# Late loads moved behind the last stack loads, and new positions for the attention steps

**Trace summary.** One profiled execution on the slowest core, in us unless ns is written; L12 is line 12 of the kernel. 1 busy time (PEld: TensorE's weight loads), 2 busy tenths in 40 slices (PEclk: granted clock), 3 DMA queues, 4 the chain that ended last, 5 costly groups with the idle time before them and its releaser, 6 DMA issues.

```text
span 257.6 us, 4450 instructions; the slowest of 8 cores (254.8 to 257.6 us)
## 1 busy us (share of the span) xinstructions
PE 224.1 (87%) x1590; PEld 185.3 (72%) x1590; DVE 197.8 (77%) x410; ACT 157.9 (61%) x446; POOL 74.6 (29%) x97
## 2 busy tenths in 40 slices
PE   0498494999879999899999999998997999999990
PEld 0383173777657777677797787777897999899990
DVE  2043637588889999999872379875899999999954
ACT  1010467687889998899784027866566498885100
POOL 5006300111211355741844054000000048193003
PEclk9999778699999999999999999999999999999997
DMA  6959859995781740000079940000089797000002
GB/s 104 371 147 220 179 197 178 269 391 193 183 180 66 166 82 4 0 4 0 4 234 299 291 156 1 0 3 0 3 247 296 215 305 245 0 0 3 0 1 81
DMA packets 10966, 34.27 MB, mean 133 GB/s; under 512 B 1600, under 2 KB 2624, under 8 KB 8640
## 3 DMA queue, kind: packets, MB, share of 16 engines
q1 hardware_dynamic: 10080, 31.17, 43.4%
q10 hardware_dynamic: 864, 2.82, 3.6%
HBM read 29.26 MB, written 4.72 MB: 132 GB/s over the span
## 4 chain that ended last, share of the span: by engine, by line
PE 39%; DVE 37%; DMA 12%; ACT 5%; issue 4%; POOL 2%; POOLq 0%; DVEq 0%; ACTq 0%
DMA qk_scr<-stage 8%; DVE neg_max L980 7%; PE psum L537 6%; DVE w_lo L1106 5%; PE psum L485 4%; DMA w_qk<-in_w_qk 4%; PE psum L512 3%; DVE h_hi L1098 3%; DVE max_run L1110 3%; DVE prob L1001 3%; PE psum L558 3%; DVE h_lo L1099 3%; PE psum L593 2%; DVE logits L1129 2%; DVE attn_t L986 1%
## 5 line engine op out<-in xcount | busy, mean ns | idle before, releaser
L759 ACT ACTIVATE prob<-psum,neg_max 128x512 f32<-128x512 f32 (+3 forms) x128 | 65.8, 536 | 8.8 <-DVE neg_max L980 8.4
L980 DVE TENSOR_REDUCE neg_max<-psum 128x1 f32<-128x384 f32 (+1 forms) x96 | 43.3, 498 | 6.4 <-PE psum L522 5.5
L512 PE MATMUL psum<-k_stack,q_stack 128*128 128x512 f32 (+3 forms) x128 | 41.1, 390 | 7.1 <-ACT prob L759 7.0
L537 PE MATMUL psum<-ident,prob 128*128 128x128 f32 x320 | 42.6, 273 | 0.8 <-POOL prob L859 0.8
L537 PEld LDWEIGHTS psum<-ident,prob 128*128 128x128 f32 x320 | 35.9, 142 | 1.8 <-issue 1.0
L512 PEld LDWEIGHTS psum<-k_stack,q_stack 128*128 128x128 f32 x128 | 22.1, 198 | 18.2 <-ACT prob L759 13.6
L859 POOL TENSOR_TENSOR prob<-prob,weight 128x128 f32<-128x128 f32 (+1 forms) x32 | 15.8, 514 | 66.3 <-DVE weight L995 66.0
L675 PE MATMUL psum<-slots_t,w 128*128 128x128 f32 x256 | 30.0, 275 | 0.9 <-ACT slots_t L803 0.9
L675 PEld LDWEIGHTS psum<-slots_t,w 128*128 128x128 f32 x256 | 29.3, 192 | 1.2 <-issue 1.1
L485 PE MATMUL psum<-x_t,w_qk 128*128 128x256 f32 x64 | 21.4, 465 | 9.8 <-DMA w_qk<-in_w_qk 9.8
L759 ACT ACTIVATION_READ_ACCUMULATOR prob<-psum,neg_max 128x1 f32 x128 | 27.4, 214 | 0.0
(11 more groups left out here) (141 smaller groups left out, 461.1 us busy)
## 6 DMA issues: line engine op xcount, KB each, us to landing
w<-in_w SPq DMA_DIRECT2D x16, 1024.0 KB, 9.0
qk_scr<-stage SPq DMA_DIRECT2D x16, 256.0 KB
q_stack<-qk_scr SPq DMA_DIRECT2D x8, 256.0 KB, 4.5
k_stack<-qk_scr SPq DMA_DIRECT2D x8, 256.0 KB, 5.4
slot_raw<-in_slot ACTq DMA_DIRECT2D x1, 1024.0 KB, 12.2
q_stack<-qk_scr SPq DMA_DIRECT2D x8, 128.0 KB, 4.9
k_stack<-qk_scr SPq DMA_DIRECT2D x8, 128.0 KB, 6.2
b_sb<-in_b SPq DMA_DIRECT2D x1, 1024.0 KB, 11.5
```

The costliest lines, as they stand in the source:

```text
L512: mm(s_bank(n)[:, col:col + KEYS[qt]], q_stack[hg % 2][:, branch, a % GH, P * qt:P * qt + P], k_stack[hg % 2][:, a % GH, 0:KEYS[qt]], star ...
L537: last = mm(t_bank(n)[:, col + P * (qt - j):col + P * (qt - j) + P], prob[a % P_SLOTS][:, branch, P_COL[qt] + P * j:P_COL[qt] + P * j + P] ...
L759: last = ac(prob[a % P_SLOTS][:, branch, P_COL[qt]:P_COL[qt] + KEYS[qt]], s_bank(n)[:, col:col + KEYS[qt]], ACT.Exp, scale=-1.0, bias=neg_ ...
L980: last = v.tensor_reduce(neg_max[:, a, branch, qt:qt + 1], s_bank(n)[:, col:col + KEYS[qt]], AX.X, ALU.min)
```

**Timings so far.**

| what | before |
|---|---|
| time, median of 3 runs | 259.85 us |
| time of the profiled execution | 259.53 us |
| its span on the slowest core | 257.6 us (254.8 to 257.6) |
| PE busy | 224.1 us (87%) |
| DVE busy | 197.8 us (77%) |
| ACT busy | 157.9 us (61%) |
| POOL busy | 74.6 us (29%) |
| share of the ending chain: PE, DVE, DMA, ACT | 39%, 37%, 12%, 5% |
| largest piece of that chain | DMA qk_scr<-stage 8% |

**Computes.**

```python
# attention, per sequence
Q, K, V = X @ Wq.T, X @ Wk.T, X @ Wv.T              # split into 16 heads; Q and K into two branches
A1, A2 = causal(Q1 @ K1.T / 4), causal(Q2 @ K2.T / 4)
O = (softmax(A1) - lam * softmax(A2)) @ V            # lam: one number per head
O = O / sqrt(mean(O * O) + 1e-5) * rms_scale * 0.2   # per head
x = layernorm(X + concat(O) @ Wo.T)
# feed-forward
logits = einsum(xn, sn)                              # xn, sn: rms-normed x and slot embeddings
slots = dispatch_softmax(logits).T @ xn
eo = gelu(slots @ w1 + b1) @ w2 + b2                 # 8 experts, 256 -> 1024 -> 256
out = layernorm(x + combine_softmax(logits) @ eo)
```

**Change tried.** The positions of the steps in the units are set anew: the projections of groups 2 and 3 begin at units 1, 5, 11 and 19 in place of 6, 11, 16 and 21, and within one of them QL stands about three units behind QH in place of one. The late loads are split: the three small constants stay behind group 1's stack loads, with a semaphore of their own, and w_o, x, the biases and the first expert's weights are issued behind group 3's stack loads. GpSimd's scaling of w_o moves from group 0's step MR to group 1's, behind that group's power. The waits follow the new semaphores.

```diff
--- before.py
+++ after.py
@@ -77,15 +77,15 @@
 
 
 
-HEAD_STEPS = (("CR", 0, 6.0), ("CW", 0, 8.5), ("CD", 0, 9.1), ("T", 0, 10.7), ("TE", 0, 11.2), ("T", 1, 11.4),
-              ("T", 2, 13.1), ("TE", 1, 14.3), ("TE", 2, 14.8))
-GROUP_STEPS = (("PW", 0, 29.8), ("PV", 0, 33.2), ("PV", 1, 37.5), ("PV", 3, 42.1), ("PV", 2, 44.5), ("OC", 0, 47.4),
-               ("OS", 0, 49.3), ("MS", 0, 50.1), ("MR", 0, 52.2), ("RW", 0, 55.9), ("RT", 0, 56.9), ("RX", 0, 59.4))
-QK_STEPS = (("Q0", 0.3), ("Q1", 1.3), ("Q2", 2.3), ("QK", 3.3), ("QH", 4.3), ("QL", 5.3))
-QK_FROM = {(2, 0): 6, (2, 1): 11, (3, 0): 16, (3, 1): 21}
+HEAD_STEPS = (("CR", 0, 6.4), ("CW", 0, 7.2), ("CD", 0, 9.3), ("T", 0, 10.9), ("T", 1, 11.2), ("TE", 0, 12.0),
+              ("T", 2, 13.3), ("TE", 1, 14.4), ("TE", 2, 14.9))
+GROUP_STEPS = (("PW", 0, 27.3), ("PV", 0, 31.8), ("PV", 1, 38.0), ("PV", 3, 41.6), ("PV", 2, 41.8), ("OC", 0, 47.7),
+               ("OS", 0, 49.2), ("MS", 0, 50.2), ("MR", 0, 52.3), ("RW", 0, 55.1), ("RT", 0, 56.4), ("RX", 0, 59.5))
+QK_STEPS = (("Q0", 0.7), ("Q1", 2.4), ("Q2", 2.6), ("QK", 4.1), ("QH", 5.0), ("QL", 7.9))
+QK_FROM = {(2, 0): 1, (2, 1): 5, (3, 0): 11, (3, 1): 19}
 OTHER_STEPS = (("LD", 0, 0, 2.5), ("LA", 0, 0, 4.5))
 
-LATE_PV = (("PW", 0, 67.1), ("PV", 0, 69.5), ("PV", 1, 72.7), ("PV", 3, 73.4), ("PV", 2, 73.5))
+LATE_PV = (("PW", 0, 69.6), ("PV", 0, 69.9), ("PV", 1, 72.6), ("PV", 3, 72.7), ("PV", 2, 72.9))
 
 
 
@@ -315,8 +315,8 @@
         def s_seq(h, u):
             return NU * h + u
 
-        (first_in, qk_in, v_in, mask_in, slot_in, lam_in_s, ident_in, late_in, b_in) = (sem(x) for x in (
-            "first_in qk_in v_in mask_in slot_in lam_in_s ident_in late_in b_in").split())
+        (first_in, qk_in, v_in, mask_in, slot_in, lam_in_s, ident_in, const_in, wo_in, x_in, b_in) = (sem(x) for x in (
+            "first_in qk_in v_in mask_in slot_in lam_in_s ident_in const_in wo_in x_in b_in").split())
         w_in = [sem(f"w_in{e}") for e in range(E)]
         (misc_ready, qk_hi, staged, scores_ready, masked, exp_done, trans_ready, o_ready, o_copied,
          o_squared, ms_ready, inv_ready, wide_ready, dve_chain, pool_chain, slot_squares, slot_norms,
@@ -440,14 +440,14 @@
                         for k in range(2):
                             load_stack(a, k)
                     if (a, b) == (1, 1):
-
-                        for dst, name, s in ((w_o, "w_o", late_in), (rms_col, "rms_col", late_in),
-                                             (head_mean, "head_mean", late_in), (x_res, "x", late_in),
-                                             (gamma, "gamma", late_in), (b1_sb, "b1", b_in), (b2_sb, "b2", b_in)):
-                            sp.dma_start(dst[:], t[name]).then_inc(s, 16)
-                        for e in range(W_EARLY):
-                            sp.dma_start(w1_sb[e][:], t["w1"][e]).then_inc(w_in[e], 16)
-                            sp.dma_start(w2_sb[e][:], t["w2"][e]).then_inc(w_in[e], 16)
+                        for dst, name in ((rms_col, "rms_col"), (head_mean, "head_mean"), (gamma, "gamma")):
+                            sp.dma_start(dst[:], t[name]).then_inc(const_in, 16)
+
+                for dst, name, s in ((w_o, "w_o", wo_in), (x_res, "x", x_in), (b1_sb, "b1", b_in), (b2_sb, "b2", b_in)):
+                    sp.dma_start(dst[:], t[name]).then_inc(s, 16)
+                for e in range(W_EARLY):
+                    sp.dma_start(w1_sb[e][:], t["w1"][e]).then_inc(w_in[e], 16)
+                    sp.dma_start(w2_sb[e][:], t["w2"][e]).then_inc(w_in[e], 16)
 
 
                 sp.wait_ge(scores_ready, NU * H)
@@ -565,7 +565,7 @@
 
                         pe.wait_ge(o_squared, a + 1)
                         if a == 0:
-                            pe.wait_ge(late_in, 16 * 5)
+                            pe.wait_ge(const_in, 16 * 3)
                         for qt in range(NT):
                             last = mm(misc_bank(n)[:, GH * qt:GH * qt + GH],
                                       o_sq[a % 2][:, P * qt:P * qt + P], head_mean[:], start=True, stop=True)
@@ -581,7 +581,7 @@
                     elif kind == "WR":
 
                         pe.wait_ge(exp_done, NU * H - S_BANKS + a + 1)
-                        pe.wait_ge(late_in, 16 * 5)
+                        pe.wait_ge(x_in, 16)
                         mm(psum[:, a, 0:D], ident[:], x_res[:, a, :], start=True, stop=False)
                     elif kind == "WO":
 
@@ -879,14 +879,15 @@
                         else:
                             g.tensor_tensor(lo, whole, hi.bitcast(F32), ALU.subtract).then_inc(sn_split, 1)
                     elif kind == "MR":
-                        if a == 0:
-
-                            pool.wait_ge(late_in, 16 * 5)
-                            g.tensor_scalar(w_o[:], w_o[:], rms_col[:, 0:1], 1.0 - LAMBDA_INIT, ALU.mult, ALU.mult)\
-                                .then_inc(wo_scaled, 1)
                         if a < HG - 1:
                             pool.wait_ge(ms_ready, a + 1)
                             g.tensor_tensor(inv_rms[:, a], mean_sq[:, a], minus_half, ALU.pow).then_inc(inv_ready, 1)
+                        if a == 1:
+
+                            pool.wait_ge(const_in, 16 * 3)
+                            pool.wait_ge(wo_in, 16)
+                            g.tensor_scalar(w_o[:], w_o[:], rms_col[:, 0:1], 1.0 - LAMBDA_INIT, ALU.mult, ALU.mult)\
+                                .then_inc(wo_scaled, 1)
 
 
                 for qt in range(NT):
```

**Effect.** The kernel now needs 3.7% less time.

The changed kernel takes 0.9626 of the time before (95% interval 0.9592 to 0.9661): 250.1 us beside 259.85, 9.7 us less. (The median of all six of its runs, 252.88 us, includes runs in which half of the chip had a lower clock; the ratio leaves those out.)

What follows compares the result with a forecast made beforehand. VectorE, idle about 6 us of 36 to 74 us mostly through waits for ScalarE's high halves, was the bound; 5.0 x 0.8 + 0.4 - 0.5, about 4 us less, gave 255.9 us, range 252.8 to 259.3 us.

Steps and rivals of the forecast that it cites:

- VectorE's wait for the high halves: Between 36 and 74 us, VectorE waits 5.0 us for ScalarE's high halves; 3.5 to 5 us of it should go.
- The move of the loads, priced at 0.4 us by ScalarE's wait: Late loads share the scratch store's queue; ScalarE stood still for it only 0.4 us, so moving them gains 0.4 us.
- Behind this stretch I expect the same pace: After the 36 to 74 us stretch, the pace was to stay unchanged, with no gain in the sum.
- 0.5 us taken back for the projecting work and the lowered clock: In the 36 to 74 us stretch, projecting work remains and the denser start may meet the lowered clock: about 0.5 us lost.
- The strongest way to the other side: Slow-clocked TensorE limits first heads, w_o scaling delays a late head's weights: 1 to 2 us lost; slower by over 0.3%: 0.11.

**Why the prediction named the right wait and was short by more than half.**

The main cause of the 9.7 us is one pair: the projections of groups 2 and 3 come earlier and with room behind them, and the late loads are out of the scratch stores' way. On the kernel before, the pair alone gave 0.9754 of the time, 6.4 us. Neither part does it by itself: the new positions alone made the kernel slower (1.0175, +4.5 us), the moved loads alone gave 1.4 us (0.9947). The other positions give the remaining 3.3 us, of which the weights' earlier step accounts for 2.2 us: with that step put back the kernel took 0.9712 (0.9662 to 0.9761) in place of 0.9626 (0.9592 to 0.9661), so the intervals just miss each other and the 2.2 us are known only roughly.

Added in this order the terms are: the moved loads 1.4 us for a forecast of 0.4, the projections' new positions 5.0 us for a forecast of 3.5 (4.0 for the waits less 0.5), and the other positions 3.3 us, for which the forecast had nothing. Over half of the missing 5.8 us is the term that was left out.

- **VectorE's wait for the high halves (ScalarE's share of a projected bank): right, on a condition.** The prediction said that 3.5 to 5 of VectorE's 5.0 us of waiting would go. None is left in the trace after, and with the loads already moved the new positions took the time from 0.9947 to 0.9754, which is 5.0 us. That this equals the waits is in part luck: the ends of the two intervals allow 2.9 to 7.1 us, and a higher TensorE clock, told below, may be in it.
- **The move of the loads, priced at 0.4 us by ScalarE's wait: this step failed.** The 0.4 us was what the order of before left exposed: ScalarE came to the store's buffer only when the store was nearly done. The move by itself measured 1.4 us (0.7 to 2.1 by its interval); where the part above 0.4 comes from was not followed. With group 3's first high half wanted 11 us earlier (53.2 us in place of 64.0), the same queue costs far more: with the loads put back into the changed kernel ScalarE waited 10.89 us for the store and the time rose to 1.007, 11.5 us above the changed kernel. The 5.0 us that the prediction took for the positions were to be had only with the move. The page "DMA: Bandwidth & Descriptors" of the Trainium skill says, in "Queues, rings and completion order", that each DMA engine takes one queue row's descriptors in ring order. The trace agrees: the store issued behind the loads needed 17.59 us and landed at 64.1 us, while with the loads moved away it had landed by 55.06 us at the latest, when the stack load that waits for it was issued.
- **"Behind this stretch I expect the same pace": this step failed, and it is the term left out of the sum, the largest miss.** The prediction priced none of the heads' own new positions. The weights' step CW moved from behind the maximum of a head's last-but-one unit to ahead of it; GpSimd starts its scaling at once, and VectorE runs one more maximum out of PSUM before its own. The steady head fell from 4.97 to 4.63 us, the 0.33 us that VectorE's first scaling saves (809 ns to 476). The prediction's own row showed VectorE busy in all of the 4.97 us; what it did not ask was whether each of those operations ran at its own speed. The page "SBUF — State Buffer" of the Trainium skill says, under "Who interferes with whom", that VectorE and GpSimd share one pair of SBUF ports and hold it exclusively. The trace agrees: GpSimd's operations of 400 and 612 ns lengthen the first VectorE scaling beside them and leave the second, which starts when they are done, at 407 to 414 ns. Where GpSimd went on with a cast of 803 ns, or with the scaling of w_o (1172 ns), the second took 760 or 1281 ns.
- **0.5 us taken back for the projecting work and the lowered clock: nothing was lost to the clock.** In the kernel before, TensorE was busy for 2.14 of the 5 us from 40 us on, and its clock then was 0.53 from 45 to 50 us, between its two levels of 1.2 and 2.4 GHz and close to the lower. After, it was busy for 3.82 us in the same place and the clock stayed at 1.00.
- **The strongest way to the other side: it happened only at the end and small.** The first heads did not become limited by TensorE. Late on, heads 12 to 15 did take 16.49 us between their GpSimd scalings in place of 14.71, 1.8 us more. The scaling of w_o, 1.12 us of GpSimd that now stands there, has a part in it: with the loads and this scaling moved and all positions as before the same heads took 15.42 us, 0.7 more, and with the projections' new positions alone, the scaling not moved, 14.71 again. The larger part goes with the weights' earlier step: with that step put back in the changed kernel they took 15.04 us. That step also moves the marks between which this is measured, so what it costs there stays open.

These windows of 5 us carry the point on the clock, for before, after, the loads alone and both parts (PE's busy time stands first behind the length, PEclk third from the end):

```profile
40.00:45.00 5.00, 2.14 (x10) 1.59 (x11) 3.45 (x11) 3.77 (x14) 0.00 (x0) 0.79 1.06 169
45.00:50.00 5.00, 5.00 (x17) 3.48 (x16) 3.40 (x9) 3.23 (x14) 0.97 (x2) 0.53 1.06 231
```

```profile
40.00:45.00 5.00, 3.82 (x19) 2.48 (x19) 3.45 (x12) 3.96 (x17) 0.90 (x2) 1.00 1.08 191
45.00:50.00 5.00, 4.66 (x33) 3.68 (x32) 4.71 (x12) 4.79 (x20) 1.04 (x3) 1.00 0.94 155
```

```profile
40.00:45.00 5.00, 2.07 (x10) 1.38 (x9) 3.45 (x11) 3.40 (x14) 0.00 (x0) 0.82 1.09 190
45.00:50.00 5.00, 5.00 (x17) 3.44 (x16) 3.76 (x9) 3.60 (x15) 0.97 (x2) 0.50 0.85 108
```

```profile
40.00:45.00 5.00, 4.22 (x20) 2.74 (x20) 3.83 (x12) 3.95 (x15) 0.84 (x2) 1.00 1.04 174
45.00:50.00 5.00, 4.66 (x33) 3.70 (x33) 4.84 (x13) 4.80 (x18) 0.16 (x2) 1.00 0.83 160
```

The dip goes with the late positions of the projections, not with the loads: it is there in the first and third pair and absent in the second and fourth. The other runs agree: with the projections alone put back in the changed kernel the clock was 0.63 and 0.68 in these two windows, and in the three other kernels with the early projections it was 1.00 in both. So the clock may be a part of what the positions gave; it was not separated from the waits.

What stays open: 1.1 us of the 3.3 (the other positions of the heads and groups) was not taken apart, and is not clear of the noise (0.9754 with an interval of 0.97 to 0.9808 beside 0.9712 with 0.9662 to 0.9761).

**What to carry to other kernels.**

A wait measured under one order of the work prices a transfer for that order alone: before moving its reader 11 us ahead, compare the landing (64 us) with the new time of need (53 us). Parts of a change that meet in one queue are priced together; here +4.5 and -1.4 us made -6.4. Where an engine is busy all the time, look at the duration of each of its operations beside the same shape elsewhere: a busy engine can be one that is held up inside an operation.

**What the runs showed of the hardware that was not expected.**

- VectorE's scaling of 128x512 in SBUF took 809 to 814 ns while GpSimd scaled tiles in SBUF (400 and 612 ns), and 476 ns when one more maximum out of PSUM was put between. Its scaling of 128x384 took 407 ns with GpSimd at rest and 1281 ns beside GpSimd's scaling of w_o (1172 ns). The profile shows the difference as busy time and not as a wait.
- A store issued behind 4.1 MB of loads on one queue landed 17.59 us after its issue, though the bytes it carries are few beside theirs (256 KB).
- TensorE's granted clock fell to 0.50 to 0.53 from 45 to 50 us in the kernel before and in the one with the loads moved alone, in which the engine had been busy for 2.1 of the 5 us before; it stayed at 1.00 in the changed kernel and in the one with loads and projections moved, in which it had been busy for 3.8 and 4.2.
